# Second attention: the probability tiles are scaled one tile later, and split and joins with them

**Trace summary.** The page is one execution under the profiler, slowest core; times in us unless marked ns, Lnnn a source line. Parts: engine busy times, 40 slices in busy tenths (PEclk is TensorE's granted clock), DMA queues, the critical chain, the costliest instruction groups (busy, mean ns, idle before and its releaser), DMA issues.

```text
span 1052.0 us, 15985 instructions
## 1 busy us (share of the span) xinstructions
PE 862.6 (82%) x5330; PEld 558.1 (53%) x5330; DVE 845.0 (80%) x1701; ACT 732.3 (70%) x1064; POOL 305.3 (29%) x419
## 2 busy tenths in 40 slices
PE   3877677778887888787797799999999999999665
PEld 3654223334444554454364476766776777677333
DVE  4545999999999999996663578888888887888496
ACT  0676666677867786786343488888888888888633
POOL 5540011101111110011242344444444444444122
PEclk9989666679999999999899799999999999999988
DMA  4400799999999999999402244544454444444200
GB/s 160 175 1 1 132 168 166 165 189 171 179 178 169 176 182 172 170 187 165 161 0 80 50 90 81 91 85 87 86 124 90 83 91 84 88 81 86 35 16 25
DMA packets 412849, 118.89 MB, mean 113 GB/s; under 512 B 402016, under 2 KB 409440, under 8 KB 412512
## 3 DMA queue, kind: packets, MB, share of 16 engines
q1 hardware_dynamic: 408880, 111.97, 56.9%
q10 hardware_dynamic: 3888, 5.91, 1.6%
HBM read 16.14 MB, written 1.05 MB: 16 GB/s over the span
## 4 chain that ended last, share of the span: by engine, by line
DVE 54%; issue 20%; PE 13%; ACT 8%; POOL 2%; DMA 2%; ACTq 1%; DVEq 0%; POOLq 0%; SPq 0%
DVE arena L1226 26%; DVE arena L1378 8%; DVE arena L1381 8%; PE PS L686 3%; ACT arena L1028 3%; ACT arena L875 2%; DVE arena L1387 2%; DMA arena<-in_x 1%; PE PS L585 1%; DVE arena L1365 1%; PE PS L541 1%; DVE arena L1426 1%; DMA arena<-arena 1%; POOL arena L418 1%; PE PS L446 1%
## 5 line engine op out<-in xcount | busy, mean ns | idle before, releaser
L1226 DVE TENSOR_SCALAR_CACHE_REDUCE arena<-PS,arena 128x1024 f32<-128x1024 f32 x256 | 330.2, 1311 | 20.0 <-PE PS L541 2.8
L948 ACT ACTIVATE arena<-arena 128x2048 int16<-128x2048 f32 x128 | 256.3, 2002 | 97.1 <-POOL arena L343 96.6
L541 PE MATMUL PS<-arena 128*128 128x512 bf16 x512 | 181.2, 441 | 84.1 <-DVE arena L1226 81.0
L393 POOL COPY arena<-arena 128x1024 int16<-128x1024 int16 x128 | 133.1, 1040 | 211.3 <-DVE arena L1388 211.2
L1038 ACT ACTIVATE arena<-arena 128x1024 int16<-128x1024 int16 x128 | 172.5, 1348 | 0.5 <-DMA arena<-arena 0.5
L1028 ACT ACTIVATE arena<-arena 128x512 f32<-128x512 f32 x128 | 92.4, 722 | 68.7 <-DVE arena L1381 68.7
L343 POOL TENSOR_TENSOR arena<-arena 128x1 f32<-128x1 f32 x128 | 31.2, 244 | 372.0 <-DVE arena L1226 372.0
L744 PE MATMUL PS<-arena 128*128 128x512 f32 x256 | 132.5, 600 | 1.9 <-DVE arena L1378 1.9
L755 PE MATMUL PS<-arena 128*128 128x256 f32 x512 | 122.8, 383 | 0.9 <-ACT arena L1038 0.7
L541 PEld LDWEIGHTS PS<-arena 128*128 128x128 bf16 x512 | 32.5, 101 | 167.0 <-DVE arena L1226 159.8
L755 PEld LDWEIGHTS PS<-arena 128*128 128x128 f32 x512 | 98.2, 192 | 16.2 <-ACT arena L1038 2.4
(11 more groups left out here) (175 smaller groups left out, 1286.3 us busy)
## 6 DMA issues: line engine op xcount, KB each, us to landing
arena<-arena SPq DMA_TRANSPOSE x256, 4.2
arena<-in_ctxT SPq DMA_DIRECT2D x4, 512.0 KB, 11.2
arena<-in_Wq SPq DMA_DIRECT2D x1, 2048.0 KB, 7.7
arena<-in_Wo SPq DMA_DIRECT2D x1, 2048.0 KB, 13.2
arena<-in_x ACTq DMA_DIRECT2D x1, 1024.0 KB, 10.4
arena<-in_Wg SPq DMA_DIRECT2D x1, 1024.0 KB, 5.4
arena<-in_Wu SPq DMA_DIRECT2D x1, 1024.0 KB, 7.9
arena<-in_Wd SPq DMA_DIRECT2D x1, 1024.0 KB, 5.3
```

Source lines behind the costliest of these rows:

```text
L393: po.tensor_copy(EP[j % NP], sE[:, j % 2, :].bitcast(i16).rearrange("p (c i) -> p i c", i=2)).then_inc(l_sp, 1)
L541: last = nc.tensor.matmul(bank(2 * half + n), QT[:, u, :], kT[:, (u % H0) // 2, half * 1024 + n * 512:half * 1024 + (n + 1) * 512], start= ...
L948: nc.scalar.activation(e16[:, u % 4, :], nS[:, u % 2, :], ACT.Exp, bias=nb1[:, u % 2:u % 2 + 1], scale=-1.0, accum_out=sA[:, u:u + 1]).the ...
L1226: V.tensor_scalar(nS[:, u % 2, half * 1024:(half + 1) * 1024], PS[:, 2 * half:2 * half + 2, :].rearrange("p a b -> p (a b)"), nsq[:, u:u + ...
```

**Timings so far.**

| what | value |
|---|---|
| time, median of 3 runs | 1059.32 us (1058.92 to 1059.4) |
| profiled execution: time, span | 1054.07 us, 1052.0 us |
| busy over the whole span: TensorE, VectorE, ScalarE, GpSimd | 862.6, 845.0, 732.3, 305.3 us |
| 720 to 800 us, second attention: TensorE, VectorE, ScalarE, GpSimd | 76.03, 67.97, 68.09, 36.63 of 80 us |
| granted TensorE clock from 640 to 960 us | 1.00 of full speed |
| reciprocal ahead of the scaling (L1387), idle before | 48.8 us, of which 48.3 us behind the exponential (L1028) |

**Task.**

```python
q = _rmsnorm(hidden_states @ Wq + bq, qn_w)        # per head of 128
k = _rmsnorm(encoder_hidden_states @ Wk + bk, kn_w)
scores = jnp.einsum('bhsd,bhed->bhse', q, k) * scale + attention_mask
probs = softmax(scores)
out = jnp.einsum('bhse,bhed->bhsd', probs, v)
return out @ Wo
```

**Change tried.** VectorE's step for tile u + 3 takes its maximum behind the scaling of tile u + 1 instead of u + 2. On GpSimd, each split between two other steps is one tile lower; on ScalarE, the joins stand one place later among the exponentials. The lists of TensorE and of the DMA queue stay.

```diff
@@ GpSimd
             split(3)
-            split(4)
             query_norm(3)
             for n in range(NB * H1):
-                split(2 * n + 5)
+                split(2 * n + 4)
                 if n % H1 == 2 and n > H1:
                     input_norm(n // H1 - 1)
-                split(2 * n + 6)
+                split(2 * n + 5)
                 if n + 4 < NB * H1:
                     query_norm(n + 4)
@@ ScalarE
             exps1(3)
+            exps1(4)
             join(0)
-            exps1(4)
+            exps1(5)
             join(1)
-            exps1(5)
-            join(2)
             for n in range(NH):
                 query_copies(n + 4)
                 exps1(2 * n + 6)
                 o_copy(n)
+                join(2 * n + 2)
+                exps1(2 * n + 7)
                 join(2 * n + 3)
-                exps1(2 * n + 7)
-                join(2 * n + 4)
@@ VectorE
             softmax_max(2)
-            probabilities(1)
...
                     u = NJ * b + j
-                    probabilities(u + 2)
+                    probabilities(u + 1)
                     if u % 2 == 0 and u:
                         mean_squares(u // 2 + 2)
                     softmax_max(u + 3)
```

**After the run.** The kernel now needs 4.7% more time.

The kernel takes 1108.66 us (median; 1106.84 to 1112.3) where the kernel before took 1059.12 us in the same comparison: 1.0473 times as long, 95% interval 1.0446 to 1.0501, or 49.5 us more. The profiled execution took 1108.57 us, its span is 1106.5 us. The granted TensorE clock from 640 to 960 us is 1.00 in both traces, and in those of the three experiments, so the clock plays no part in this stage.

The account below looks back on a forecast made before the run. The prediction took a once-a-head loop through TensorE, VectorE and ScalarE as the bound: 64 x (6.85 - 6.34) = 33 us more than before, giving 1092 us, 8 times in 10 between 1076 and 1110.

Parts of the forecast that it names:

- The loop that was broken: VectorE scales the tile whose maximum it just found, waiting for each exponential, 37.1 us in 320; the change ends this.
- The loop that was closed: Values of one head lead through squares, mean squares, maximum, exponential and moved join to the next head's values: 6.85 us.
- The removed waits: VectorE's waits for exponentials, 37.1 us in 320; predicted to return as waits for squares and, on TensorE, the join.
- the head before: Time per head in the kernel before, taken from 101 splits, two tiles a head: 2 x 320 / 101 = 6.34 us.
- the new loop: From one head's values to the next through TensorE, VectorE and ScalarE: 6.72 us from rows, 6.85 us with estimated hand-offs.
- The two hand-offs: Squares to mean squares and join to values, not in the rows; estimated at 0.13 us together.
- The way to the other side: Join ready before TensorE's values; output-copy wait goes too, 23 us, ending at 1037 us; faster by over 0.2%: 0.12.

**Why the prediction was right, and by what it was short.**

**The main cause.** ScalarE's join of a head's second tile, 2n+3, was moved behind the exponential of tile 2n+7, which belongs to a head two further on. TensorE needs that join for the values of head n+1. The exponential needs its maximum, VectorE's list has the mean squares of head n+4 ahead of that maximum, and these need TensorE's squares, which stand behind the values of head n in TensorE's list. So from one head's values to the next there runs a loop through three engines that takes 6.91 us, longer than the 6.17 us that a head took before, and longer than any engine's own work: with the same work and ScalarE's list put back, a head took 5.80 us. With ScalarE's list alone put back, and the late scaling kept, the kernel took 1034.29 us; with the joins alone moved in the kernel before (1058.45 us), it took 1113.05 us. The joins make the whole loss.

**The loop that was broken: right.** The prediction said that the late scaling ends VectorE's wait for the exponential. That wait, 37.1 us between 640 and 960 us, is gone from the trace. What it is worth shows only where the joins stay in place: there the kernel is 24 us faster than before, a head takes 5.80 us, and 60% of the chain of waits between 640 and 960 us is TensorE's own instructions.

**The loop that was closed: right.** Its edges were foretold from values over squares, mean squares, maximum and exponential to the join, and the chain of the changed kernel shows them in this order. With the mean squares put behind the maximum in the changed kernel, two of the edges went, a head took 6.49 us on average instead of 6.91, and the kernel 1085.82 us. The removed waits came back where the prediction put them: from 640 to 960 us VectorE waits 61.7 us for the squares, and TensorE 47.0 us for the join.

**The step that was mis-sized: the head before.** The prediction took 33 us from 64 heads x (6.85 us for the new loop - 6.34 us for a head before), and 49.5 us came, so that the time lies only 1.3 us below the upper end of its range. The larger error is the 6.34 us, 64 x (6.34 - 6.17) = 11 us: it counts waits of GpSimd's split as if they were tiles. In the same 320 us the kernel before has 104 splits, but only 101 waits, since a split that finds its tile ready shows no wait. A window's edges also blur the count; over the whole stage a head took 6.17 us. The smaller error is the 6.85 us, measured 6.91, 4 us in 64 heads. These six rows of the changed kernel's timeline (start us, us, engine, line, operation) show where the 0.06 us went:

```profile
727.80 0.50 PE L731 MATMUL PS<-arena 128*128 128x1 f32 x4
...
728.34 0.16 DVE L1363 TENSOR_SCALAR arena<-PS 128x2 f32<-128x2 f32 x1 [1.02 <-PE PS L731]
...
729.92 0.72 ACT L1027 ACTIVATE arena<-arena 128x512 f32<-128x512 f32 x1 [1.07 <-DVE arena L1379]
...
730.64 1.33 ACT L1037 ACTIVATE arena<-arena 128x1024 int16<-128x1024 int16 x1
...
732.02 1.99 PE L754 MATMUL PS<-arena 128*128 128x256 f32 x8 [1.03 <-ACT arena L1037]
...
734.71 0.50 PE L731 MATMUL PS<-arena 128*128 128x1 f32 x4
```

Mean squares to exponential is 1.58 us (1.57 foretold) and exponential to join 0.72 (0.72). Values to squares is 734.71 - 732.02 = 2.69 us instead of 2.59: the eight matmuls of the values take 1.99 us after a wait, and 1.89 us in the kernel before. The two hand-offs are 0.09 us together (730.64 + 1.33 to 732.02 is 0.05, 727.80 + 0.50 to 728.34 is 0.04), for which the prediction had set 0.13, an estimate that no row gave; being too long, it hid part of what was missing at the values. With the heads as measured the sum would have been 64 x (6.91 - 6.17) = 47 us; the 2 us that are left were not traced.

**The way to the other side: right in its direction, near in its number partly by luck.** It held that the join might be ready ahead of the values, so that TensorE's wait for the output copy, 17.9 us in 320 us, would go as well, and gave 1037 us. With the joins left where they were and the scaling late, the kernel took 1034.29 us. But that wait fell to 5.1 us and not to nothing: with 320 / 6.17 = 51.9 heads in the stretch before and 320 / 5.80 = 55.2 there, this is 64 x (17.9 / 51.9 - 5.1 / 55.2) = 16 us. The other 8 us lie in TensorE's busy time in the profile, 301.74 us before and 314.14 us there, which is 5.82 and 5.69 us a head; the prediction had no term for it.

**The order within an engine.** The Trainium skill, in "PSUM — Partial Sum Buffer", section "Engine vs sequencer instructions", calls the queues of ScalarE, VectorE and GpSimd strictly first in, first out, and says that matmuls start in program order. The trace agrees: in the changed kernel each join starts behind the exponential that the list has ahead of it, and TensorE's matmuls stand still for 47.0 us in 320 us at the values, with later matmuls behind them.

**What to carry to other kernels.**

- When a step is moved on one engine's list, ask which engine needs its result first, and what the step that it now stands behind waits for. If that wait leads back, over the other lists, to the same consumer one round earlier, the loop's length is a lower bound of the round, however idle the engines are.
- A late step and the steps that "follow" it are separate changes. Here late scaling with the joins in place gives 1034.29 us, and the joins alone 1113.05 us; together they looked like one bad idea.
- Count rounds by starts of an instruction, not by its waits.

**What was not expected.**

- TensorE was 95% busy in mid-stage before (76.03 of 80 us), which left room for 5% at most if busy time were work. With late scaling and the joins in place a head took 5.80 instead of 6.17 us, 6% less. These rows are the kernel before and that kernel from 720 to 800 us (the engines' busy time and instructions in the order TensorE, weight loads, VectorE, ScalarE, GpSimd; then clock, DMA share, GB/s):

```profile
720.00:800.00 80.00, 76.03 (x318) 57.02 (x317) 67.97 (x156) 68.09 (x120) 36.63 (x40) 1.00 0.51 101
```

```profile
720.00:800.00 80.00, 79.61 (x338) 60.13 (x338) 73.46 (x167) 71.88 (x127) 38.89 (x43) 1.00 0.56 106
```

  TensorE has 318 matmul records in the kernel before and 338 there. That is 6% more matmuls in 5% more busy time. The Trainium skill, "Perfetto Trace Analysis", section "Identifying the Most-Contended Engine", says that matmul busy time is not a good measure of how close a kernel is to roofline, because pipelined matmuls look smaller in the trace. The trace agrees in kind, with a small number.
- Late scaling is worth 24 us with the joins in place, and with the joins late it shows next to nothing: 1108.66 us with it and 1113.05 us without, from two comparisons whose intervals (1.0446 to 1.0501 and 1.0497 to 1.0539) just touch. From the first to the last maximum the two took 438.6 and 437.0 us, so in the stage itself it gains nothing there.
